# Sums of squares of q and k: VectorE's reduction or ScalarE's accumulator, in a decoder layer

**Profiler page.** How to read it: one execution, slowest core, us unless ns; L and a number is a source line. 1 busy time by engine, 2 the same in 40 slices (tenths; PEclk the granted TensorE clock), 3 DMA queues, 4 the chain that set the end, 5 groups by cost and what they waited for, 6 DMA issues and landing times.

```text
span 616.3 us, 9920 instructions
## 1 busy us (share of the span) xinstructions
PE 523.9 (85%) x3120; PEld 447.1 (73%) x3120; DVE 516.8 (84%) x1178; ACT 363.5 (59%) x794; POOL 269.0 (44%) x206
## 2 busy tenths in 40 slices
PE   3857799799899898979989979796568999999992
PEld 1446697687787687968768769686457888888882
DVE  2869989999989999998999999987989865656548
ACT  3896687676777757858757767775423442232230
POOL 2525545764653756555656554433533022222200
PEclk9888999999999989999989999897869999999997
DMA  9000300000120000030003000000011011110002
GB/s 291 31 1 1 136 2 2 1 1 2 60 76 0 0 0 0 0 136 0 0 0 102 0 1 2 1 1 1 0 51 53 1 52 52 52 51 0 1 0 70
DMA packets 15965, 18.94 MB, mean 31 GB/s; under 512 B 1976, under 2 KB 12352, under 8 KB 15936
## 3 DMA queue, kind: packets, MB, share of 16 engines
q1 hardware_dynamic: 14832, 15.96, 8.1%
q10 hardware_dynamic: 1104, 2.62, 1.1%
HBM read 17.53 MB, written 1.05 MB: 30 GB/s over the span
## 4 chain that ended last, share of the span: by engine, by line
PE 50%; DVE 28%; issue 12%; ACT 6%; POOL 2%; DMA 1%; DVEq 0%; SPq 0%; POOLq 0%; ACTq 0%
PE bank L241 11%; PE bank L243 11%; PE bank L242 11%; DVE hb L949 4%; PE bank L314 4%; PE bank L338 3%; DVE nt L853 3%; PE bank L298 3%; PE bank L315 2%; DVE hb L955 2%; DVE hb L943 2%; DVE oT L927 2%; PE bank L325 1%; PE bank L327 1%; PE bank L326 1%
## 5 line engine op out<-in xcount | busy, mean ns | idle before, releaser
L1374 POOL TENSOR_TENSOR y_m<-y_m,hb 128x512 f32<-128x512 f32 x64 | 85.3, 1333 | 117.1 <-DVE hb L955 117.1
L949 DVE TENSOR_TENSOR_SCAN hb<-dA,hb 128x256 f32<-128x256 f32 x128 | 109.2, 893 | 1.5
L241 PE MATMUL bank<-whl,xhl 128*128 128x512 f32 x192 | 85.1, 443 | 4.6 <-POOL whl L1378 4.0
L243 PE MATMUL bank<-whl,xhl 128*128 128x512 f32 x192 | 77.4, 403 | 0.0
L1365 POOL TENSOR_TENSOR pT<-pT,causal 128x256 f32<-128x256 f32 x64 | 59.4, 929 | 41.0 <-ACT pT L662 40.1
L242 PE MATMUL bank<-whl,xhl 128*128 128x512 f32 x192 | 76.7, 400 | 0.0
L1417 POOL TENSOR_TENSOR whl<-wraw,whl 128x1536 fp32r<-128x1536 f32 x8 | 28.0, 3500 | 84.0 <-DVE whl L1075 84.0
L670 ACT ACTIVATE dA<-delta,a_cur 128x256 f32<-128x256 f32 x128 | 59.5, 530 | 6.3 <-DVE a_cur L933 3.8
L1252 DVE TENSOR_TENSOR qk<-dA,bank 128x512 f32<-128x512 f32 x32 | 22.0, 687 | 44.6 <-PE bank L243 44.6
L764 ACT ACTIVATE dA<-bank 128x512 f32<-128x512 f32 x32 | 19.2, 598 | 67.7 <-PE bank L243 67.7
L298 PE MATMUL bank<-ident,qk 128*128 128x128 f32 x256 | 38.2, 288 | 24.3 <-DVE oT L927 18.6
(11 more groups left out here) (175 smaller groups left out, 1543.0 us busy)
## 6 DMA issues: line engine op xcount, KB each, us to landing
wraw<-in_experts SPq DMA_DIRECT2D x8, 768.0 KB, 4.8
wraw<-in_wkqv SPq DMA_DIRECT2D x9, 512.0 KB, 6.0
wo_raw<-in_woT SPq DMA_DIRECT2D x4, 512.0 KB, 3.6
wraw<-in_wkqv ACTq DMA_DIRECT2D x3, 512.0 KB, 9.1
y_acc<-in_x SPq DMA_DIRECT2D x1, 1024.0 KB, 8.7
out<-xn SPq DMA_DIRECT2D x4, 256.0 KB, 2.2
o_s<-in_xT ACTq DMA_DIRECT2D x1, 512.0 KB, 4.9
qT<-in_xT ACTq DMA_DIRECT2D x1, 512.0 KB, 6.4
```

The lines of the kernel that those rows point to most:

```text
L241: pe.matmul(dst, s[HI], m[HI], start=n == 0, stop=False)
L243: last = pe.matmul(dst, s[LO], m[HI], start=False, stop=n == len(pairs) - 1)
L949: last = dve.tensor_tensor_scan(hb[:, j % 2, c, :], dA[:, j % 2, c, :], hb[:, j % 2, c, :], 0.0, ALU.mult, ALU.add)
L1374: pool.tensor_tensor(y, y, hb[:, j % 2], ALU.add).then_inc(s_ysum, 1)
```

**Starting point.**

| | before |
|---|---|
| time, median of 3 (us) | 617.37 (615.9 to 618.81) |
| profiled execution: time, span (us) | 618.15, 616.3 |
| granted TensorE clock, mean | 0.955 |
| busy share PE, VectorE, ScalarE, GpSimd | 85%, 84%, 59%, 44% |
| chain that ended last: PE, VectorE, issue, ScalarE | 50%, 28%, 12%, 6% |

**Task.**

```python
def rmsnorm(x, w):
    return x * jax.lax.rsqrt(jnp.mean(x * x, axis=-1, keepdims=True) + EPS) * w

q = (x @ wq.T).reshape(Bx, Tx, N_HEADS, D_HEAD).transpose(0, 2, 1, 3)
k = (x @ wk.T).reshape(Bx, Tx, N_HEADS, D_HEAD).transpose(0, 2, 1, 3)
q, k = rmsnorm(q, q_norm_w), rmsnorm(k, k_norm_w)
q, k = apply_rope(q, rope_cos, rope_sin), apply_rope(k, rope_cos, rope_sin)
scores = LOGIT_SOFTCAP * jnp.tanh(q @ k^T * scale / LOGIT_SOFTCAP)   # then causal softmax, times v, times wo
```

**Patch.** ScalarE squares each head of a k or q tile by itself and writes the head's sum through the accumulator output; VectorE's reductions and their semaphore are gone. `ss` has one buffer for each parity of the unit, and ScalarE waits before the first tile of a unit until the norm factors of two units before are made.

```diff
-        ss = sb("ss", [P, 4, G])
+        ss = sb("ss", [P, 2, 4, G])
...
                 else:
+                    if f == 0 and not (isinstance(U, int) and U < 2):
+                        act.wait_ge(s_stat, U * CHAIN + (1 - 2 * CHAIN))
                     if not (isinstance(U, int) and U == 0 and f < 2):
                         act.wait_ge(s_squared, U * 4 + (f - 1))
-                    act.activation(squares[:, f % 2, :], proj[f % 2][:, :], ACT.Square).then_inc(s_raised, 1)
+                    for h in range(G):
+                        at = slice(h * DH, (h + 1) * DH)
+                        last = act.activation(squares[:, f % 2, at], proj[f % 2][:, at], ACT.Square,
+                                              accum_out=ss[:, par, f, h:h + 1])
+                    last.then_inc(s_squared, 1)
                     act.activation(qk[:, f, :], proj[f % 2][:, :], ACT.Copy).then_inc(s_copied, 1)
...
-            def squares_of(U, x_):
-
-                dve.wait_ge(s_raised, U * 4 + (x_ + 1))
-                dve.tensor_reduce(ss[:, x_, :], squares[:, x_ % 2, :].rearrange("p (h d) -> p h d", h=G),
-                                  mybir.AxisListType.X, ALU.add).then_inc(s_squared, 1)
...
-                    dve.tensor_scalar(nx[:, 1::2, :], ss[:, 1::2, :], 1.0 / DH, RMS_EPS, ALU.mult, ALU.add)
-                    return dve.tensor_scalar(nx[:, 0::2, :], ss[:, 0::2, :], 1.0 / (DH * c2), RMS_EPS / c2, ALU.mult, ALU.add)
+                    dve.tensor_scalar(nx[:, 1::2, :], ss[:, par, 1::2, :], 1.0 / DH, RMS_EPS, ALU.mult, ALU.add)
+                    return dve.tensor_scalar(nx[:, 0::2, :], ss[:, par, 0::2, :], 1.0 / (DH * c2), RMS_EPS / c2, ALU.mult, ALU.add)
...
-                ahead(2)
...
-                ahead(3)
...
-                ahead(0)
...
-                ahead(1)
```

More of the change, by code:

```diff
@@ L165, in build @@
         s_whi, s_split = sem("w_high"), [sem(f"w_split{x}") for x in range(3)]
-        s_proj, s_copied, s_raised, s_squared, s_stat, s_scaled = (sem(n) for n in (
-            "projected", "proj_copied", "raised", "squared", "norm_step", "q_scaled"))
+        s_proj, s_copied, s_squared, s_stat, s_scaled = (sem(n) for n in (
+            "projected", "proj_copied", "squared", "norm_step", "q_scaled"))
         s_turned, s_evac, s_yadd, s_scores, s_tanh, s_exp, s_masked = (sem(n) for n in (
@@ L1093, in unit @@
                 nf = norm_factors(U + 1, (u + 1) % 2) if after else iter(())
[L1095 to L1099, removed]
                 def weights(part, at):
@@ L1207, in _ @@
             d0, d1 = make_delta(0), make_delta(1)
-            squares_of(0, 0)
             split_xdbl(0)
@@ L1211, in _ @@
             dve.memset(rz[:, :, :], 0.0).then_inc(s_bcfree, 1)
-            squares_of(0, 1)
-            squares_of(0, 2)
             one_plus(0)
@@ L1216, in _ @@
             dve.tensor_scalar(a_s[:, :, :], a_s[:, :, :], -1.0, None, ALU.mult).then_inc(s_ready, 1)
-            squares_of(0, 3)
             run(nf0, 7)
@@ L1228, in _ @@
             run(d0, 1)
-            squares_of(1, 0)
             run(d0, 1)
@@ L1234, in _ @@
             start_y(1)
-            squares_of(1, 1)
             dve.wait_ge(s_du[0], 1)
```

**Predicted.** The prediction took a chain of waits as the bound: TensorE up to head 1's row sums, then VectorE from the reciprocal to the attention output's low half. It summed 617.4 + 12 - 4 = 625 us, 8 times in 10 within 605 to 650.

**After the run.** The edit cost 1.2% of the run time.

| | before | after |
|---|---|---|
| time, median (us) | 616.67 (615.9 to 618.81, 4 runs) | 624.7 (621.78 to 626.22, 4 runs) |
| ratio of the mean times | | 1.0119, interval 1.0073 to 1.0165 |
| profiled execution: span (us) | 616.3 | 624.5 |
| VectorE busy in it (us) | 516.8 | 486.9 |
| ScalarE busy in it (us) | 363.5 | 394.9 |

What follows compares the result with a forecast made beforehand.

Steps and rivals of the forecast that it cites:

- The direction: Whole kernel: slower, chance 0.55; within 0.5%, 0.18; faster by over 0.5%, 0.27.
- the main reason: In a unit, the reductions stand where VectorE waits; the added work lies on ScalarE, nearly full in the first half.
- none of the four reductions stands in the stretch that VectorE leads: From the reciprocal to the attention output's low half VectorE leads; two reductions stand before, two after; 2.7 us a unit.
- 4 us credited for the reductions: Whole run: time returned by removing VectorE's reductions, 4 us of their 43.3 us.
- 0.27 us for a head's square and 0.15 us for its accumulator, 4.7 us a unit: ScalarE's k and q tiles: 4 x 0.42 - 0.50 = 1.2 us more a tile, 4.7 us a unit.
- 0.8 us a unit reaches VectorE through the decay of head 1, 12 us over 15 units: Two tiles ahead of head 1's decay delay it 1.95 us; past 1.18 us slack, 0.8 us reaches VectorE's leading stretch.
- The other way: Nearly free accumulator, delay within slack, VectorE 1 us earlier a unit: 617.4 - 16 = 601 us; faster by over 0.5%: 0.27.

**Why the prediction was right, and where its steps were not.**

The prediction said 625 us, within 605 to 650; the kernel took 624.7, against 616.67 before. The direction and the main reason hold. The sum came out through terms that were wrong one by one.

**The main cause.** The change moved work from an engine that was waiting to an engine on which other work depends. Taking the reductions out of the kernel before, with nothing in their place, gave 617.99 us against 617.6: their 43.3 us were worth nothing that can be measured. Putting them back beside the accumulators gave a ratio of 1.0134 against 1.0119 without them. So the whole 1.2% comes from what ScalarE was given, 0.52 us a tile. By the starts of the norm factors' last step, 8.2 us of the profiled spans were lost like this:

- 1.5 us ahead of unit 0, where ScalarE leads. Counted from its first square, its four tiles put the factors 2.17 us later; that square happened to begin 0.68 us sooner in this execution. With only the first unit's four tiles in the old way the 2.17 us became 0.00, and the kernel took 622.58 us.
- 1.1 us between the factors of units 0 and 1, where TensorE's clock stood longer at its lower level: the same products took 5.72 us at a granted clock of 0.50 against 4.44 at 0.68. Whether the change causes this is open: with ScalarE's loop written out, and the same code ahead of it, the step was 0.06 us.
- about 1.8 us at the two jumps back of ScalarE's loop (two steps of 0.99 and 0.95 us, of which 0.08 stay without the jump). Written out in line, the kernel took 622.14 us; the same edit in the kernel before changed nothing (ratio 0.9989, interval up to 1.0003).
- about 2.2 us in small steps of 0.15 to 0.35 us in the nine other units up to the twelfth. They are there with and without VectorE's reductions, shrink to between 0.05 and 0.22 us when the accumulator reads are left off, and to at most 0.13 us when the squares are whole as well, so they are ScalarE's doing.

What is left, 1.6 us, lies mostly in the step into unit 15 and isn't assigned: it differs from kernel to kernel by more than that, and goes with the granted clock there. These parts are of one execution of each kernel. In time, the two gains (622.58 and 622.14 us against 624.7) are not clear of the changed kernel's spread of 621.78 to 626.22 us, and its profiled execution was the slowest of its four.

**That none of the four reductions stands in the stretch that VectorE leads: right.** It was read from the chain of waits, against the busy share of 84% and 47.20 of 50 us, which suggested a large gain. With the change, the idle time ahead of the reciprocals went from 6.6 to 32.7 us; with the reductions alone taken out, to 29.6. A busy VectorE was not the limit at the places where the reductions stood.

**4 us credited for the reductions: too much.** It was a hedge without a row. Measured: nothing clear of noise, 0.4 us the wrong way in the kernel before, and 1.3 us the right way beside the accumulators (626.02 against 624.7).

**0.27 us for a head's square and 0.15 us for its accumulator, 4.7 us a unit: wrong size, by more than twice.** A head took 0.25 us in all, 0.16 for the square and 0.09 for the read, and a unit 2.1 us more. The 0.15 had no row. The 0.27 had one, eight copies in 2.18 us, but that time runs to the end of the last copy, and the copies have a per-partition scale operand, which the square has not. The next instruction of ScalarE in the kernel before shows the distance between starts:

```profile
262.83 0.95 ACT L670 ACTIVATE dA<-delta,a_cur 128x256 f32<-128x256 f32 x2
```

The eight copies began at 260.81, so they start 0.25 us apart; squares without an accumulator, on as many elements, start 0.16 us apart. The Trainium skill ("ScalarE: Activation LUTs", section "What ACT_TABLE_LOAD costs") gives each such pointer operand about 93 ns; the trace agrees, with a difference of 0.09 us.

**0.8 us a unit reaches VectorE through the decay of head 1, 12 us over 15 units: wrong route and wrong size.** This is the term that failed. The slack of 1.18 us between the end of the decay and its scan took the delay up. In the unit that follows the jump, where ScalarE is latest, the decay ended at 265.41 and the scan that needs it began at 265.71; over the whole run VectorE idles 1.5 us ahead of its scans, in the kernel before and in the changed one. The timeline of the changed kernel, ScalarE and VectorE:

```profile
264.48 0.93 ACT L676 ACTIVATE dA<-delta,a_cur 128x256 f32<-128x256 f32 x2
...
265.71 1.27 DVE L949 TENSOR_TENSOR_SCAN hb<-dA,hb 128x256 f32<-128x256 f32 x2
```

The route that the small steps take in its stead was read, not isolated. In unit 6, where TensorE's lag is 4.53 us, GpSimd's last mask starts 4.93 us later than before. It waits for ScalarE's exponential. The weight split behind it starts 4.72 us later, and 4.72 us is the lag of VectorE from there to the unit's end. GpSimd, the kernel before and then the changed one:

```profile
210.03 0.74 POOL L1365 TENSOR_TENSOR pT<-pT,causal 128x256 f32<-128x256 f32 x1
211.40 2.39 POOL L1378 TENSOR_TENSOR whl<-wraw,whl 128x1024 fp32r<-128x1024 f32 x1 [0.63 <-DVE whl L826]
```

```profile
214.96 1.20 POOL L1349 TENSOR_TENSOR pT<-pT,causal 128x256 f32<-128x256 f32 x1 [0.41 <-ACT pT L668]
216.12 2.39 POOL L1362 TENSOR_TENSOR whl<-wraw,whl 128x1024 fp32r<-128x1024 f32 x1
```

**The other way, a head at 0.3 us and the time at 601 us: wrong, and the most useful error.** A head took 0.25 us and the kernel was 1.2% slower. The price of that way let VectorE, freed of 2.7 us a unit, come 1 us earlier in each of 16 units, against the prediction's own reading that the reductions stand where it waits. The run without reductions and accumulators, a cost of nothing at all on ScalarE, took 617.99 us, and no accumulator could have been better than that.

**Not in the sum at all: the start and the jump.** The prediction priced 15 repeated units. ScalarE led the start, busy for 23.5 of the 26 us from 16 to 42 us, and its four tiles there cost 2.17 us, more than any repeated unit. Nor did it ask what 28 more instructions a unit do to a loop body. That the sum still gave 625 is luck: of its 12 us for the repeated units 2.2 were measured, the 4 us taken off were not there, and the start, the jumps and the clock, which it left out, made up for them.

**What to carry to other kernels.**

Before work is moved off a busy engine, look in the chain of waits for the very instructions that would go: if they stand where that engine waits for another, their busy time is worth nothing, and the test is cheap (take them out and put a constant in place of their result). Price the receiving engine at the start and the end of the kernel too, not only in the repeated unit. Take a cost from a row with the same kinds of operands, and count what the change does to the length of a loop's body.

**What the runs showed of the hardware.**

- An activation with an accumulator output shows as two instructions, and the read adds 0.09 us to the distance between starts although its row says 215 ns. Four 128-column squares take 0.64 us, four with accumulators 1.00, one of 512 columns 0.48 us.
- ScalarE's first square began anywhere between 19.80 and 20.62 us in eight profiled executions, and the norm factors of unit 0 moved with it: they came 21.61 to 21.64 us after it in all four kernels whose first tiles are as before.
- TensorE's clock made a difference of over a microsecond in one place: the same products took 5.72 us at a granted clock of 0.50 (the lower level, 1.2 GHz) and 4.44 us at 0.68.
- A jump back cost time here when the loop's body had grown. ScalarE's body of four units cost nothing measurable before and with 12 more instructions a unit; with 28 more, four reads a tile among them, the tanh behind the jump began 1.5 us late, each of two jumps put the unit 0.9 us later, and the instruction queue moved 26 transfers instead of 14 (20 with the loop written out; 17 with that of the kernel before written out). The profile puts the idle time down to whichever engine finished last. Where between 12 and 28 the step lies was not measured, nor was the length of the body separated from the kind of instruction added: that it is instructions being fetched again is an inference from the queue. The Trainium skill ("Runtime: NRT & Kernel Launch", section "Instruction fetch mechanics") says that a taken branch whose target is outside the window of held instructions has to fetch it before execution goes on; the run of the changed kernel with the loop written out agrees with that. Its figure for the window, 512 instructions, was not tested.
